# Applying three layer normalisations on VectorE instead of ScalarE

### Which function is being tuned?

```python
x = L0_attn_hidden_states                       # (16, 256, 128)
xn = _layernorm(x)                              # n = 0, "lna"
x = x + attention(xn, Wq, Wk, Wv, Wo) + spiking_ffn(xn, W_fc, W_proj)
xn = _layernorm(x)                              # n = 1, "x1n", z_tok
# inside L1_attn_ref(xn):
h = _layernorm(xn, ln1_w, ln1_b)                # n = 1, "x1n", zh_tok
x2 = xn @ short_W.T + (sigmoid(...) * wkv(k, v)) @ att_Wo.T
g = _layernorm(x2, ln2_w, ln2_b)                # n = 2, "x2n"
rkv = sigmoid(gr @ ffn_Wr.T) * (square(relu(gk @ ffn_Wk.T)) @ ffn_Wv.T)
x = x + (x2 + rkv) + fourier_mix(xn)
```

### What was edited?

The three steps `lna`, `x1n` and `x2n` go from ScalarE's list to VectorE's, with the same place numbers, but for `x2n` (53 becomes 54.24, behind `x2s` at 53.74) and some places in the lists of the start and the end, which are put right behind the statistics. The activation with scale and bias becomes a tensor_scalar with a multiply and an add. VectorE waits at `x1n` for the earlier reader of the tile (`h_ready`). GpSimd's part is as it was.

```diff
-    ACTS: {"lna": 0.81, "xnT": 1.75, "V": 4.56, "fc0": 6.51, "fc1": 9.26, "y": 11.65},
-    DVE: {"ln": -0.42, "xnT": 2.39, "rope0": 4.07, "rope1": 4.42, "rope2": 6.43, "rope3": 6.87, "rope4": 8.5},
+    ACTS: {"xnT": 1.75, "V": 4.56, "fc0": 6.51, "fc1": 9.26, "y": 11.65},
+    DVE: {"ln": -0.42, "lna": 0.81, "xnT": 2.39, "rope0": 4.07, "rope1": 4.42, "rope2": 6.43, "rope3": 6.87,
+          "rope4": 8.5},
...
-    ACTS: {"x1t": 31.97, "x1n": 35.82, "zhT": 37.49, "zT": 40.28, "k": 42.2, "v": 44.95, "wkv2": 45.7, "r": 46.98,
-          "x2": 50.94, "x2t": 51.76, "x2n": 53, "gT": 57.79, "kk0": 58.72, "kk1": 59.66, "kk2": 60.6, "gr": 61.85,
...
-    DVE: {"lif0": 13.51, "lif1": 17.45, "xadd": 18.4, "x1/0": 25.42, "x1/1": 32.21, "x1s": 33.67, "mix": 40.33,
...
+    DVE: {"lif0": 13.51, "lif1": 17.45, "xadd": 18.4, "x1/0": 25.42, "x1/1": 32.21, "x1s": 33.67, "x1n": 35.82,
+          "mix": 40.33, "wkv0": 43.84, "wkv1": 45.76, "my": 47.12, "wkv3": 47.82, "wkv4": 48.08, "wkv6": 49.84,
+          "wkv5": 50.52, "wkv7": 51.72, "x2s": 53.74, "x2n": 54.24, "gmix": 58.95, "kv1": 65.94, "fin": 69.51},
...
-            def ln_apply(it, chunk, n, dst, src, second, tiles, each=1, part=0):
-
-
-                act.wait_ge(ln_step[n], it.count(chunk, LN_PARTS[n] * LN_STEPS[n], (part + 1) * LN_STEPS[n]))
-                for j in tiles:
-                    act_fn(dst[:, j, :], src[:, j, :], ACT.Identity, bias=small[n][:, SHIFT2 if second else SHIFT, j:j + 1],
-                           scale=small[n][:, RSTD2 if second else RSTD, j:j + 1]).then_inc(normed[n], each)
...
+            def ln_apply(it, chunk, n, dst, src, second, tiles, each=1, part=0):
+
+
+                dve.wait_ge(ln_step[n], it.count(chunk, LN_PARTS[n] * LN_STEPS[n], (part + 1) * LN_STEPS[n]))
+                for j in tiles:
+                    ts(dst[:, j, :], src[:, j, :], small[n][:, RSTD2 if second else RSTD, j:j + 1],
+                       small[n][:, SHIFT2 if second else SHIFT, j:j + 1], ALU.mult, ALU.add).then_inc(normed[n], each)
...
+                    elif name == "lna":
+                        ln_apply(it, chunk, 0, x_tok, x_tok, False, range(S // P), part=b)
+                    elif name == "x1n":
+
+                        reuse(dve, h_ready, it, chunk, 1, span)
+                        ln_apply(it, chunk, 1, zh_tok, z_tok, True, span.tiles, span.each)
+                        dve.wait_ge(normed[1], it.count(chunk, 2 * NT, NT))
+                        ln_apply(it, chunk, 1, z_tok, z_tok, False, span.tiles, span.each)
+                    elif name == "x2n":
+                        ln_apply(it, chunk, 2, g_tok, g_tok, False, span.tiles, span.each)
```

More of the change, by code:

```diff
@@ L88 @@
           "kk0": 59.75, "kk1": 59.99, "kk2": 60.45, "gr": 61.02, "kk3": 63.24, "kv0": 64.82, "kv1": 65.1},
-    ACTS: {"x1t": 31.97, "x1n": 35.82, "zhT": 37.49, "zT": 40.28, "k": 42.2, "v": 44.95, "wkv2": 45.7, "r": 46.98,
-          "x2": 50.94, "x2t": 51.76, "x2n": 53, "gT": 57.79, "kk0": 58.72, "kk1": 59.66, "kk2": 60.6, "gr": 61.85,
-          "kk3": 62.49},
-    DVE: {"lif0": 13.51, "lif1": 17.45, "xadd": 18.4, "x1/0": 25.42, "x1/1": 32.21, "x1s": 33.67, "mix": 40.33,
-          "wkv0": 43.84, "wkv1": 45.76, "my": 47.12, "wkv3": 47.82, "wkv4": 48.08, "wkv6": 49.84, "wkv5": 50.52,
-          "wkv7": 51.72, "x2s": 53.74, "gmix": 58.95, "kv1": 65.94, "fin": 69.51},
+    ACTS: {"x1t": 31.97, "zhT": 37.49, "zT": 40.28, "k": 42.2, "v": 44.95, "wkv2": 45.7, "r": 46.98, "x2": 50.94,
+          "x2t": 51.76, "gT": 57.79, "kk0": 58.72, "kk1": 59.66, "kk2": 60.6, "gr": 61.85, "kk3": 62.49},
+    DVE: {"lif0": 13.51, "lif1": 17.45, "xadd": 18.4, "x1/0": 25.42, "x1/1": 32.21, "x1s": 33.67, "x1n": 35.82,
+          "mix": 40.33, "wkv0": 43.84, "wkv1": 45.76, "my": 47.12, "wkv3": 47.82, "wkv4": 48.08, "wkv6": 49.84,
+          "wkv5": 50.52, "wkv7": 51.72, "x2s": 53.74, "x2n": 54.24, "gmix": 58.95, "kv1": 65.94, "fin": 69.51},
     POOL: {"x1s": 35.17, "diff": 38.78, "wkv2": 46.34, "wkv4": 48.73, "fx": 53.65, "x2s": 53.86, "gT": 57.94,
@@ L101 @@
           "rope4/0": -4.03, "fc0/0": 1.08, "fc1/0": 2.2, "y/0": 2.9, "dft0": 10.45, "dft1": 12.78, "dft2": 14.36},
[L102 to L105, removed]
+    ACTS: {"xnT/0": -8.41, "V/0": -5.91, "fc0/0": 0.23, "fc1/0": 1.29, "y/0": 3.6, "dft0": 10.7, "dft1": 12.74,
+          "dft2": 13.7},
+    DVE: {"ln/0": -11.91, "lna/0": -11.41, "cut0": -10.45, "xnT/0": -10.08, "cut1": -8.99, "rope0/0": -8.78,
+          "rope1/0": -8.45, "rope2/0": -5.64, "rope3/0": -5.23, "rope4/0": -1.84, "cut2": -1.31},
     POOL: {"ln/0": -9.89, "rope0/0": -7.74, "rope1/0": -5.75, "rope2/0": -5.45, "rope3/0": -3.87, "rope4/0": -3.56,
@@ L117 @@
           "gr@1": 47.72, "kk3@1": 48.41, "kv0@1": 48.72, "kv1@1": 52.66},
-    ACTS: {"x2": 3.34, "x1t@0": 3.41, "x2t": 4.95, "x2n": 5.49, "x1n@0": 6.5, "x1t@1": 7.66, "gT": 9.34,
[6 rows of a table removed]
-    DVE: {"wkv5": 0.08, "wkv6": 0.4, "wkv7": 5.25, "x2s": 5.92, "x1s@0": 7.85, "x1s@1": 10.46, "gmix": 11.95,
[5 rows of a table removed]
+    ACTS: {"x2": 3.34, "x1t@0": 3.41, "x2t": 4.95, "x1t@1": 7.66, "gT": 9.34, "zhT@0": 9.79, "zT@0": 11.72,
[5 rows of a table added]
+    DVE: {"wkv5": 0.08, "wkv6": 0.4, "wkv7": 5.25, "x2s": 5.92, "x2n": 6.42, "x1s@0": 7.85, "x1n@0": 8.35,
[6 rows of a table added]
     POOL: {"fx": 4.55, "x2s": 6.07, "x1s@0": 7.58, "gT": 9.34, "x1s@1": 10.46, "diff@0": 11.8, "kk0": 14.56,
@@ L505, in program @@
                         weave(it, chunk, int(step[-1]), int(step[4]))
-                    elif step.startswith("ln/") and it.kind != "start":
+                    elif step.startswith("ln/") and not (it.kind == "start" and step == "ln/0"):
                         load_tok(it, chunk, int(step[-1]))
@@ L794, in program @@
                         act_fn(o_T[:, 4 * G:4 * G + 4, at:at + P], heads(o_bank, 4), ACT.Copy).then_inc(oT_ready, 1)
[L795 to L803, removed]
                     elif name == "xnT":
```

### What does the profiler show before the change?

One profiled execution on the slowest core, in us unless ns is written; L12 is line 12 of the kernel. 1 busy time (PEld: TensorE's weight loads), 2 busy tenths in 40 slices (PEclk: granted clock), 3 DMA queues, 4 the chain that ended last, 5 costly groups with the idle time before them and its releaser, 6 DMA issues. The chain is left out here.

```text
span 746.9 us, 14936 instructions
## 1 busy us (share of the span) xinstructions
PE 667.2 (89%) x4250; PEld 452.0 (61%) x4250; DVE 535.8 (72%) x1211; ACT 507.8 (68%) x1628; POOL 518.1 (69%) x556
## 2 busy tenths in 40 slices
PE   4399999889999999899999999899999999897736
PEld 3376677567655667566665667566665667454324
DVE  6255746698768897598768897598767897476581
ACT  1277776868697677867687677867687677874522
POOL 4175957677777788687777778686778778645443
PEclk9599999999999999999999999999999999999877
DMA  7211212021201202021111202021111202000000
GB/s 232 67 46 34 66 29 75 5 63 31 54 26 35 71 18 60 0 60 46 49 28 32 74 14 63 0 56 49 46 32 28 77 13 60 3 14 1 0 14 15
DMA packets 35463, 31.50 MB, mean 42 GB/s; under 512 B 6112, under 2 KB 32480, under 8 KB 35424
## 3 DMA queue, kind: packets, MB, share of 16 engines
q1 hardware_dynamic: 35424, 31.03, 15.4%
HBM read 7.94 MB, written 2.10 MB: 13 GB/s over the span
## 5 line engine op out<-in xcount | busy, mean ns | idle before, releaser
L769 ACT ACTIVATE probs<-s_bank,negmax 128x256 f32<-128x256 f32 (+1 forms) x512 | 208.1, 433 | 94.4 <-DVE negmax L933 94.4
L1150 POOL TENSOR_TENSOR probs<-probs,rden 128x512 f32<-128x512 f32 x192 | 210.8, 1107 | 81.0 <-DVE rden L989 80.9
L933 DVE TENSOR_REDUCE negmax<-s_bank 128x2 f32<-128x512 f32 (+1 forms) x192 | 122.8, 680 | 39.4 <-PE s_bank L595 39.1
L1158 POOL TENSOR_TENSOR direct<-direct,crossed 128x256 f32<-128x256 f32 x160 | 125.2, 807 | 34.4 <-DVE crossed L1007 34.3
L590 PE MATMUL s_bank<-k_rot,q_rot 64*128 64x256 f32 (+1 forms) x1024 | 111.8, 348 | 33.6 <-ACT probs L769 27.2
L785 ACT ACTIVATE probsT<-t_bank 128x512 f32<-128x512 f32 x192 | 118.6, 621 | 20.1 <-PE t_bank L607 19.7
L590 PEld LDWEIGHTS s_bank<-k_rot,q_rot 64*128 64x128 f32 x1024 | 77.4, 191 | 63.2 <-issue 39.2
L607 PE MATMUL t_bank<-ident,probs 128*128 128x128 f32 x768 | 112.5, 276 | 1.5 <-POOL probs L1150 1.5
L769 ACT ACTIVATION_READ_ACCUMULATOR probs<-s_bank,negmax 128x1 f32 x512 | 112.0, 219 | 0.0
L607 PEld LDWEIGHTS t_bank<-ident,probs 128*128 128x128 f32 x768 | 87.7, 140 | 36.4 <-issue 24.6
L625 PE MATMUL o_bank<-probsT,v_sb 128*64 128x256 f32 (+1 forms) x640 | 104.6, 439 | 2.0 <-ACT probsT L785 2.0
(11 more groups left out here) (156 smaller groups left out, 1277.3 us busy)
## 6 DMA issues: line engine op xcount, KB each, us to landing
q_rot<-direct SPq DMA_DIRECT2D x256, 64.0 KB, 2.0
k_rot<-direct SPq DMA_DIRECT2D x64, 64.0 KB, 2.0
x_tok<-in_x_rows SPq DMA_DIRECT2D x16, 128.0 KB, 2.4
x_cm<-in_x_cols SPq DMA_DIRECT2D x8, 256.0 KB, 3.1
out_cols<-fin SPq DMA_DIRECT2D x7, 256.0 KB, 2.1
o_T<-in_wq SPq DMA_DIRECT2D x1, 512.0 KB, 5.2
wo<-in_wo SPq DMA_DIRECT2D x1, 512.0 KB, 6.0
rot<-in_rot SPq DMA_DIRECT2D x1, 384.0 KB, 4.3
```

What stands on the lines that cost most here:

```text
L769: ins = act_fn(p[:, i, :], s[:, i, :], ACT.Exp, bias=negmax[:, u % S_BUFS, i:i + 1], accum_out=den[:, u % P_BUFS, i:i + 1])
L933: nc.vector.tensor_reduce(negmax[:, u % S_BUFS, 0:n], heads(s_bank[u % S_BUFS], n), AX_X, ALU.max, negate=True).then_inc(negmax_done, 1)
L1150: tt(p, p, rden[:, u % P_BUFS, 0:n].unsqueeze(2).broadcast_to([P, n, 512 // n]), ALU.mult).then_inc(normed_p, 1)
L1158: tt(direct[i % NR][:, odd, :], direct[i % NR][:, odd, :], crossed[i % 2][:, 1 - odd, :], ALU.add).then_inc(rope_done, 1)
```

### How fast was the old version?

| what | value |
|---|---|
| time, median of 3 runs | 750.12 us (748.11 to 751.2) |
| profiled execution: its time, its span | 748.66 us, 746.9 us |
| TensorE matmul busy | 667.2 us (89%) |
| VectorE busy | 535.8 us (72%) |
| ScalarE busy | 507.8 us (68%) |
| GpSimd busy | 518.1 us (69%) |
| ScalarE applying normalisations | 4 groups of 32 instructions, 479 to 530 ns each (median) |

### What did the forecast say?

The prediction took TensorE to bound the kernel, waiting mostly for ScalarE's exponentials. Minus 9.6, plus 12, plus 4 made about 6 us slower than 750.1 us: 756 us, range 746 to 768 us.

### Faster or slower?

Change in run time: +2.8%.

The changed kernel takes 769.55 us (median of 4 runs, 768.09 to 772.4), the kernel before 750.66 us beside it: 1.028 times, 95% interval 1.025 to 1.030. It is slower by 19 us; the profiled execution took 772.4 us, its span is 770.6 us.

A forecast was written before the change was run, and what follows sets the result against it.

The forecast's parts named there:

- TensorE bounds the kernel: Whole kernel: TensorE busy 89% of the span; its largest wait, 200 to 600 us, is for ScalarE's exponentials, 10.5 us.
- Layer 1: At x1n: eight scalings mostly fit VectorE's 2.12 us idle time; exponentials start 2 us earlier, TensorE gains at most 9.6 us.
- Layer 2: At x2n: statistics wait, GpSimd delay, scalings and rope products make maxima and exponentials late; 1.5 us a chunk, 12 us lost.
- The wait for GpSimd's statistics: At x2n: VectorE stands until statistics are ready, just before 364.74 us, ahead of the rope products and maxima.
- Layer 0: At lna: one place falls into VectorE's idle time; the other delays the maxima perhaps 0.5 us, 4 us over 8 chunks.
- strongest way to the other side: TensorE's slack swallows the delay at x2n, the gain at x1n comes whole: near 743 us; faster by over 0.5%: 0.21.

### Why was the prediction wrong?

The cause of the 19 us is that GpSimd's instructions hold up VectorE's scalings. An activation on ScalarE took 477 to 547 ns wherever it stood. A scaling on VectorE takes 331 to 339 ns at the shortest, but 499 to 685 ns on the mean, as it stands until GpSimd's running instruction ends: 81 of the 128 took 331 to 347 ns, the other 47 took 944 to 1,267 ns, and each of the 47 ended 0.08 us after the end of a GpSimd instruction. The 128 took 79 us where 43 would have done. VectorE works its list in order, so what stood behind them came late, and TensorE waited. With the 128 scalings replaced, at the same places, by VectorE instructions of the same tiles that GpSimd doesn't hold up (row maxima, 0.28 us each; the normalisation left out), the kernel took 739.4 us: 30 us less than the changed kernel's 769.6 us and 10.5 us less than the kernel before. With GpSimd's next step alone moved out of the way of one pair, that pair fell from 2.40 to 0.60 us and the kernel to 761.9 us, while the same move in the kernel before changed nothing (748.9 against 748.8 us).

The Trainium skill, "SBUF — State Buffer", section "Who interferes with whom", states a mechanism for this: VectorE and GpSimd share a port pair as an exclusive lock, a `tensor_scalar` whose operands meet the conditions can run in a mode that needs it, whoever issues first keeps it for the whole instruction and the other fully blocks, and a `tensor_reduce` never contends on trn2. The traces agree: in one pair the two scalings end at 359.20 and 360.34 us, GpSimd's two instructions at 359.12 and 360.26 us, and none of the 128 maxima is stretched (267 to 289 ns). In which mode the scalings ran, no run here shows.

Point by point:

- *TensorE bounds the kernel, through a loop of scores, maxima and exponentials; what delays the maxima delays TensorE.* Half right. VectorE being late does cost TensorE's time, but by other paths: TensorE waits for `xnT_rest`, with which the projections of a sequence begin (9.9 us between 200 and 600 us, 1.3 before), and for the second rope product (3.2 us, none before). Its wait for the exponentials hardly grew (11.8 us, 10.5 before).
- *Layer 1: the eight scalings fit into 2.12 us of VectorE's idle time, exponentials start 2 us earlier, TensorE gains 1.2 us a chunk, 9.6 us.* This step failed: the gain never came. The eight took 4.35 us, three of GpSimd's instructions standing in their way; the exponentials started when they did before, and TensorE's wait there stayed (1.38 us, 1.23 before). Moved alone, this layer made the kernel 8.8 us slower (756.6 us), though only 1.6 us of that was lost at this place; 7.4 us came where layer 0's work is done, in the four chunks in which a VectorE sum of two tiles now met GpSimd. With the hold-up taken away (row maxima in the scalings' place) the step is right to a tenth: the wait of 1.2 to 1.3 us went to zero in each of six chunks.
- *Layer 2: maxima 3.1 us late, 1.5 us a chunk, 12 us.* Delay and hold-up were right, the path was not: TensorE waited there for the second rope product and not for exponentials. With layer 0 back on ScalarE it lost 1.4 us there in each of six chunks. In the changed kernel it came to 0.7 to 1.4 us, 6.3 us over six chunks. The wait for GpSimd's statistics, which the prediction put first, is the harmless half: with the hold-up gone it was still 1.43 us long and TensorE waited for nothing there.
- *Layer 0: about 0.5 us a chunk, 4 us.* This term failed by its size, and by its path. The pair took 2.40 us, TensorE waited 1.6 to 1.8 us longer for `xnT_rest` in each of six chunks between 180 and 645 us, 10.3 us, and about 4 us more were lost at half the granted clock behind three of these waits. Moved alone, layer 0 cost 9.0 us.

So the prediction had seen a VectorE instruction stretched beside GpSimd in the kernel before (1.02 us in place of 0.17 us), charged it once, at layer 2, and left it out at the two other places where GpSimd was at work: at layer 1, where it turned a gain of 9.6 us into none, and at layer 0. By the terms, minus 9.6, plus 12, plus 4 over eight chunks became about 0, plus 6.3, plus 14 in the six chunks between 180 and 645 us, and some 5 us at the start and the end that the sum didn't have (read from two single executions that differ by 23.7 us; about 2 us are won back in small steps). Its strongest way to the other side (the delay of layer 2 swallowed, the gain of layer 1 whole), 743 us, isn't the sum of its own terms: 750.1 minus 9.6 plus 4 is 744.5 us.

The single moves don't add up. Layer 0 alone costs 9.0 us, layer 1 alone 8.8 us, layers 1 and 2 together 17.5 us, all three 19 us. With layer 0 back on ScalarE, and with layer 1 alone moved, a VectorE sum of two tiles, 0.69 us in the kernel before and in the changed one, met GpSimd instead and took 1.5 to 1.7 us in four of six chunks. Moving layer 2's scalings behind the work they had delayed, on top of GpSimd's step moved away from layer 0, gained nothing (765.8 against 761.9 us): they met other GpSimd instructions there and delayed another result. Not tried was the scaling itself in a form that GpSimd doesn't hold up; how much of the 10.5 us gain it would bring is open.

### What carries over to other kernels?

Before work goes to VectorE, look at what GpSimd does at that place, and charge a tile-to-tile scaling there the rest of GpSimd's running instruction, once for each instruction that can be held up: here 0.34 us became 0.9 to 1.3 us. Count it at every place of the list, in the terms that are to be gains too. To tell a hold-up from a bad place or too much work, put an instruction of another kind, which isn't held up, at the same places: list and waits stay, and only the suspect goes.

### What did the runs show of the hardware?

GpSimd, busy for 67% of the changed kernel's span, took no harm from its meetings with the scalings: its busy time stayed (518.1 us before, 517.2 us after). In the dense stretch at layer 0 it passed from one instruction to the next, VectorE got in between only for the scaling that was waiting, and the next scaling waited for GpSimd's next instruction. So two scalings cost two of GpSimd's instructions, 2.40 us. Where VectorE's sum of two tiles met GpSimd (layer 0 back on ScalarE), both were longer: the sum took 1.52 us in place of 0.69 us, and GpSimd's next multiply 1.63 us in place of 1.18 us.

The second thing is the clock. Windows of the changed kernel and, below, of the same place in the kernel before (start and end, length; busy us and count of TensorE's matmuls, its weight loads, VectorE, ScalarE, GpSimd; then granted clock, DMA share, GB/s):

```profile
272.50:276.00 3.50, 2.13 (x16) 0.82 (x14) 3.50 (x6) 0.70 (x3) 2.73 (x3) 1.00 0.00 0
276.70:280.30 3.60, 3.60 (x17) 3.60 (x18) 3.57 (x5) 2.96 (x14) 2.14 (x2) 0.53 0.00 0
280.30:284.00 3.70, 3.70 (x22) 2.08 (x21) 2.65 (x7) 1.08 (x2) 2.28 (x3) 1.00 0.00 0
```

```profile
268.30:271.70 3.40, 3.34 (x22) 2.60 (x22) 3.37 (x5) 2.93 (x14) 2.95 (x3) 1.00 0.00 0
```

The first window holds most of a wait of 2.06 us for `xnT_rest`: TensorE was busy for 2.13 of 3.50 us. Right behind that wait the granted clock is 0.53 for 3.6 us, that is mostly the lower level, 1.2 GHz, and then whole again; in the kernel before, with a wait of 0.33 us at that place, it stays at 1.00. TensorE falls another 1.5 us behind its time in the kernel before in that stretch. This followed three of the six such waits, so one of them, 1.74 us longer than before, cost up to 3.3 us.
